# A mixture-of-experts stage rebuilt: rows kept in SBUF, groups of 512 tokens, unsplit fp32 products

**Profiler page.** The page is one execution under the profiler, slowest core; times in us unless marked ns, Lnnn a source line. Parts: engine busy times, 40 slices in busy tenths (PEclk is TensorE's granted clock), DMA queues, the critical chain, the costliest instruction groups (busy, mean ns, idle before and its releaser), DMA issues. The chain is left out here.

```text
span 1709.7 us, 35044 instructions
## 1 busy us (share of the span) xinstructions
PE 1555.7 (91%) x12932; PEld 1423.8 (83%) x12932; DVE 1004.5 (59%) x1895; ACT 834.1 (49%) x1484; POOL 390.4 (23%) x430
## 2 busy tenths in 40 slices
PE   7999999999999999999999977999999978898750
PEld 6999999999999999999999965999999968767650
DVE  4555555555565455555556541888888863553427
ACT  4554645546455464554645532555555533520533
POOL 1110111011111001101111101444444420150657
PEclk9999999999999999999999986999999998755765
DMA  6101100110110110011010016222222114300447
GB/s 214 33 1 32 31 15 15 31 31 0 31 31 0 31 31 19 12 31 31 0 31 25 1 44 178 77 68 71 71 76 75 46 57 137 114 11 5 143 127 246
DMA packets 105307, 94.81 MB, mean 55 GB/s; under 512 B 17792, under 2 KB 103216, under 8 KB 105264
## 3 DMA queue, kind: packets, MB, share of 16 engines
q1 hardware_dynamic: 103728, 90.04, 18.1%
q0 software_dynamic: 1536, 4.20, 0.7%
HBM read 71.15 MB, written 23.07 MB: 55 GB/s over the span
## 5 line engine op out<-in xcount | busy, mean ns | idle before, releaser
L373 PE MATMUL a_ps_out<-a_wvo,a_mix_hi 128*128 128x512 f32 x1024 | 370.8, 397 | 0.9
L615 DVE TENSOR_TENSOR a_mix_lo<-a_ps_mix,a_mix_hi 128x512 fp32r<-128x512 f32 x256 | 175.4, 690 | 227.9 <-ACT a_mix_hi L494 227.0
L419 PE MATMUL a_ps_qk<-a_xT_hi,a_wqk_hi 128*128 128x256 f32 x1024 | 299.0, 292 | 2.2 <-POOL a_xT_lo L289 2.1
L419 PE MATMUL a_ps_qk<-a_xT_hi,a_wqk_lo 128*128 128x256 f32 x1024 | 290.5, 284 | 0.0
L419 PE MATMUL a_ps_qk<-a_xT_lo,a_wqk_hi 128*128 128x256 f32 x1024 | 290.2, 283 | 0.0
L375 PE MATMUL a_ps_out<-a_wvo,a_mix_lo 128*128 128x256 f32 x1024 | 289.1, 282 | 0.0
L466 ACT ACTIVATE carried<-a_ps_qk 128x512 f32<-128x512 f32 x256 | 152.7, 597 | 258.0 <-PE a_ps_qk L419 255.3
L494 ACT ACTIVATE a_mix_hi<-a_ps_mix 128x512 fp32r<-128x512 f32 x256 | 152.2, 595 | 189.3 <-PE a_ps_mix L359 189.3
L373 PEld LDWEIGHTS a_ps_out<-a_wvo,a_mix_hi 128*128 128x128 f32 x1024 | 193.4, 189 | 40.8 <-DVE a_y_and_res L627 3.6
L297 POOL TENSOR_TENSOR a_x_hl<-carried,a_x_hl 64x1024 fp32r<-64x1024 f32 x32 | 77.1, 2410 | 541.4 <-ACT a_x_hl L508 541.3
L419 PEld LDWEIGHTS a_ps_qk<-a_xT_hi,a_wqk_hi 128*128 128x128 f32 x1024 | 196.5, 192 | 4.8 <-issue 2.5
(11 more groups left out here) (263 smaller groups left out, 3307.1 us busy)
## 6 DMA issues: line engine op xcount, KB each, us to landing
carried<-x SPq DMA_DIRECT2D x32, 256.0 KB, 4.2
results<-l_zeros SPq DMA_DIRECT2D x16, 512.0 KB, 3.7
a_xT_raw<-xT SPq DMA_DIRECT2D x16, 256.0 KB, 3.8
a_y_and_res<-x SPq DMA_DIRECT2D x16, 256.0 KB, 2.8
x<-a_y_and_res SPq DMA_DIRECT2D x16, 256.0 KB, 2.2
l_x_nat<-x SPq DMA_DIRECT2D x16, 256.0 KB, 3.0
l_x_res<-x SPq DMA_DIRECT2D x16, 256.0 KB, 2.8
x<-l_y SPq DMA_DIRECT2D x16, 256.0 KB, 2.2
```

The lines of the kernel that those rows point to most:

```text
L373: pe.matmul(ps_out[:, p, :, :], mix_hi[:, j % RING, hp, :], wvo[:, k, :, :], start=start, stop=False)
L419: last = pe.matmul(dst, w, v[:, c, :], start=(n == 0), stop=(n == 3 * KC - 1))
L615: dve.tensor_tensor(lo, src, hi, ALU.subtract).then_inc(mix_lo_done, 1)
```

**Old kernel.**

- median of 3 runs: 1710.73 us (1707.26 to 1713.23)
- the profiled execution: 1711.43 us, its span 1709.7 us
- granted TensorE clock, mean: 0.922
- TensorE matmul busy: 1555.7 us (91%)
- VectorE busy: 1004.5 us (59%)
- ScalarE busy: 834.1 us (49%)
- GpSimd busy: 390.4 us (23%)

**Computes.**

```python
logits = xt @ gate_w.T
scores = jnp.sqrt(jax.nn.softplus(logits))
_, idx = jax.lax.top_k(scores + gate_b, K)             # K = 2 of E = 16 experts
w = jnp.take_along_axis(scores, idx, axis=1)
w = w / jnp.sum(w, axis=1, keepdims=True)
...
pos = jnp.sum(onehot * (jnp.cumsum(onehot, axis=0) - 1), axis=1)
valid = pos < CAP                                      # CAP = 128 rows an expert
...
g = jnp.einsum('ecd,eid->eci', buf, W1); u = jnp.einsum('ecd,eid->eci', buf, W3)
out = jnp.einsum('eci,edi->ecd', jax.nn.silu(g) * u, W2)          # I = 176
y_pairs = out[e, posc] * (w.reshape(-1) * valid)[:, None]
shared = (silu(xt @ Ws1.T) * (xt @ Ws3.T)) @ Ws2.T
x = _layernorm(x + y + shared)
```

**Modification.** The second stage also keeps its normalised rows in SBUF (y_all), and loads the gate and bias ahead. The mixture transposes them from there in groups of 512 tokens, first all groups with their logits; then it multiplies with the shared weights as the stationary operand, so that the gated rows come out transposed. The second shared product and both products of the experts run in plain fp32, without splits. Loops are unrolled, and all results are read back into the space of the transposed rows.

```diff
@@ latent_attention
-                sp.dma_start(out_pairs[:, bass.ds(u * PAIRS, PAIRS), :], y[:, :, :]).then_inc(stored, 16)
+                sp.dma_start(out_pairs[:, bass.ds(u * PAIRS, PAIRS), :], y_all[:, bass.ds(u * PAIRS, PAIRS), :]) \
+                    .then_inc(stored, 16)
...
-            sp.wait_ge(stored, 16 * (UNITS - 2))
-            sp.dma_start(rows_ahead.rearrange("p (n d) -> p n d", d=DIM), out_pairs[:, 0:GROUP, :]).then_inc(next_in, 16)
+            sp.dma_start(gate_raw, gateT.rearrange("(c p) e -> p c e", p=P)).then_inc(next_in, 16)
+            sp.dma_start(bias, gate_b.rearrange("(a e) -> a e", a=1).to_broadcast([P, EXPERTS])).then_inc(next_in, 16)
@@ mixture, SyncE: start and expert weights
-            sp.dma_start(gate_raw[:, :, :], gateT.rearrange("(c p) e -> p c e", p=P)).then_inc(gate_in, 16)
-            sp.dma_start(bias[:, :], gate_b.rearrange("(a e) -> a e", a=1).to_broadcast([P, E])).then_inc(gate_in, 16)
...
-                if not isinstance(e, int) or e >= 6:
-                    sp.wait_ge(w2_lo_done, e - 5)
-                elif e >= 3:
-                    sp.wait_ge(w_lo_done, e - 2)
+                if e >= RAWS:
+                    sp.wait_ge(ex_down, e - RAWS + 1)
@@ mixture, GpSimd: experts
             def fetch(e):
                 if e >= 4:
-                    pool.wait_ge(x_filled, TILES + e - 3)
+                    pool.wait_ge(ex_turned, e - 3)
...
             for e in range(E):
-                if e + 4 < E:
-                    fetch(e + 4)
-                if e + 2 < E:
-
-                    pool.wait_ge(w_lo_done, e + 4)
-                    pool.tensor_tensor(w_ex[:, (e + 2) % 4, 1, W13:WALL], w_raw[:, (e + 3) % RAWS, W13:WALL],
-                                       w_ex[:, (e + 2) % 4, 0, W13:WALL].bitcast(F32), ALU.subtract) \
-                        .then_inc(w2_lo_done, 1)
                 pool.wait_ge(y_copied, e + 1)
                 pool.indirect_dma_start(
                     out=results[:, :], out_offset=bass.IndirectOffsetOnAxis(ap=send_at[:, e:e + 1], axis=0),
...
+                if e + 4 < E:
+                    fetch(e + 4)
@@ mixture, TensorE: shared part
+            def up(g):
+
+                some = slice(BLOCK * g, BLOCK * (g + 1))
+                for j in range(3):
...
+                    for c in range(KC):
+                        for part, v in ((0, 0), (1, 0), (0, 1)):
+                            last = pe.matmul(banks[:, j, :], w_up[:, part, c, j, :], xT[:, v, c, some],
+                                             start=(n == 0), stop=(n == 3 * KC - 1))
...
+            def down(g):
...
+                    for k in range(2):
+                        t = 2 * i + k
+                        for c in range(2):
+                            last = pe.matmul(banks[:, 3 + i, k * DIM:(k + 1) * DIM], h_sh[g % 2][:, c, t * P:(t + 1) * P],
+                                             w_down[:, c, :], start=(c == 0), stop=(c == 1))
...
+            for g in range(GROUPS):
+                logits(g)
+                if g + 2 < GROUPS:
+                    turn_group(g + 2)
...
+            up(0)
+            up(1)
+            down(0)
+            up(2)
+            down(1)
...
@@ mixture, TensorE: experts
+            def turn_x(m):
+
+                pe.wait_ge(ex_landed[m % 4], 16 * (m // 4 + 1))
...
+            def expert_up(m):
...
                 for c in range(KC):
+                    last = pe.matmul(g_bank(m), xT_ex[:, m % 2, c, :], w_raw[:, m % RAWS, c * 2 * INNER:(c + 1) * 2 * INNER],
+                                     start=(c == 0), stop=(c == KC - 1))
...
+            for m in range(E):
+                if m + 1 < E:
+                    turn_x(m + 1)
+                expert_up(m)
+                if m >= 1:
+                    turn_h(m - 1)
+                if m >= 2:
+                    expert_down(m - 2)
```

More of the change, by code:

```diff
@@ L1353, in second_half @@
                 softmax_sum(s + 1, 1)
[L1354 removed]
+                residual(u - 1)
             softmax_start(0, 0)
@@ L1460, in mixture @@
         send_at = sb("send_at", [P, E], mybir.dt.uint32)
[L1463 to L1466, removed]
+        x_ex = routing[:, 0:2, :, :].rearrange("p n t e -> p (n t e)").rearrange("p (n d) -> p n d", d=DIM)
+        xT_ex = sb("xT_ex", [P, 2, KC, P])
+        act_ex = sb("act_ex", [P, 2, INNER])
+        h_ex = sb("h_ex", [P, 2, 2 * P])
+        hT_ex = sb("hT_ex", [P, 2, 2, P])
+        y_slot = sb("y_slot", [P, 2, DIM])
+        back = xT[:, :, :, :].rearrange("p w c t -> p (w c t)").bitcast(F32) \
+            .rearrange("p (g k n d) -> p g k n d", g=GROUPS, k=2, d=DIM)
         stats = sb("stats", [P, 4, 6])
@@ L1470, in mixture, with x_bank, g_bank, h_bank @@
         shift = sb("shift", [P, 2, 4])
[L1472 to L1477, removed]
+        banks = ctx.enter_context(nc.psum_tensor("m_banks", [P, 8, 512], F32))
+        ps_logit = banks[:, 6:8, :].rearrange("p n (t w e) -> p (n t) w e", w=2, e=E)
+        COUNT, PLAN = 5, 7
+        def x_bank(m):
+            return banks[:, 5 + m % 2, 0:DIM]
+        def g_bank(m):
+            return banks[:, m % 2, 0:2 * INNER]
+        def h_bank(m):
+            return banks[:, (2, 7)[m % 2], 0:2 * P]
+        def y_bank(m):
+            return banks[:, 3 + m % 2, 0:DIM]
         w_landed = [sem(f"w_landed{n}") for n in range(RAWS)]
@@ L1480, in mixture @@
         sent = [sem(f"sent{n}") for n in range(2)]
-        back_in = [sem(f"back_in{n}") for n in range(RING)]
+        back_in = [sem(f"back_in{n}") for n in range(4)]
         stored = sem("stored")
@@ new lines, in load_weights @@
+            def load_weights(e):
+                if e == 0:
+                    sp.wait_ge(w_hi_done, 4)
+                    sp.wait_ge(w_lo_done, 3)
+                if e >= RAWS:
+                    sp.wait_ge(ex_down, e - RAWS + 1)
+                for dst, src in weight_parts(w_raw, e % RAWS, W1T[e], W3T[e], W2T[e]):
+                    sp.dma_start(dst, src).then_inc(w_landed[e % RAWS], 16)
+            for e in (1, 2, 3, 0):
+                load_weights(e)
+            for e in range(RAWS, E):
+                load_weights(e)
@@ L1585, in _ @@
[L1585 to L1594, removed]
+                    sp.dma_start(back[:, g, k, :, :], result_tiles[:, k, GROUP * g:GROUP * (g + 1), :]) \
+                        .then_inc(back_in[g % 4], 16)
@@ L1596, in _ @@
+            for g in range(GROUPS):
+                sp.wait_ge(y_done, GROUP * (g + 1))
+                sp.dma_start(out_tiles[:, GROUP * g:GROUP * (g + 1), :], y_all[:, GROUP * g:GROUP * (g + 1), :]) \
+                    .then_inc(stored, 16)
+            sp.wait_ge(stored, 16 * GROUPS)
         @block.gpsimd
@@ L1641, in over_experts @@
                 then(out.unsqueeze(2), tree[:, :, 0:1], tree[:, :, 1:2], ALU.add)
[L1644 to L1647, removed]
-                    .then_inc(w_lo_done, 1)
             pool.wait_ge(chosen_done, 1)
@@ L1719, in inverse_deviation @@
                 pool.tensor_tensor(shift[:, i, :], mean_var[:, i, :, 0], rstd[:, i, :], ALU.mult).then_inc(rstd_done, 1)
-            for i in range(RING):
-                add_choices(0, i)
-                if i:
-                    inverse_deviation(i - 1, (i - 1) % 2)
-            with pool.Fori(1, TILES // GROUP // RING) as v:
-                for i in range(RING):
-                    add_choices(v, i)
-                    inverse_deviation(RING * v + i - 1, (i - 1) % 2)
-            inverse_deviation(TILES // GROUP - 1, 1)
+            for g in range(GROUPS):
+                add_choices(g)
+                if g:
+                    inverse_deviation(g - 1)
@@ L1731, in _, with turn_group @@
+            inverse_deviation(GROUPS - 1)
         @block.tensor
         def _(pe):
-            def turn(bank, landed, src, left=None):
-                if landed is not None:
-                    pe.wait_ge(*landed)
-                if left is not None:
-                    pe.wait_ge(xT_lo_done, left)
+            def turn_group(g):
+                if g >= 2:
+                    pe.wait_ge(xT_lo_done, g - 1)
                 for c in range(KC):
-                    last = pe.transpose(bank[:, c * P:(c + 1) * P], src[:, c * P:(c + 1) * P], ident[:, :])
+                    for t in range(GROUP):
+                        last = pe.transpose(banks[:, 2 * (g % 2) + c, t * P:(t + 1) * P],
+                                            y_all[:, GROUP * g + t, c * P:(c + 1) * P], ident[:, :])
@@ L1754, in logits @@
-            def logits(n, i):
-                pe.wait_ge(xT_lo_done, n + 1)
-                for c in range(KC):
-                    pe.matmul(ps_logit[:, n, :, :], xT_hi[:, i, c, :], gate[:, c, :, :], start=(c == 0), stop=False)
-                    last = pe.matmul(ps_logit[:, n, 0, :], xT_lo[:, i, c, :], gate[:, c, 0, :],
-                                     start=False, stop=(c == KC - 1))
-                last.then_inc(logits_filled, 1)
```

(384 more changed lines are left out.)

382 lines of the change are left out of this document (119 added, 263 removed).

**Estimate beforehand.** The prediction took TensorE to bound the shared part before the change, and a bare copy, send and fetch to lengthen each expert round after it. Sum: 1710.7 - 42 + 68 - some 6 = about 1730 us, range 1692 to 1762.

**After the run.** Change in run time: +0.62%.

The changed kernel took 1720.47 us (median of 4 runs, 1719.76 to 1721.99) beside 1710.88 us of the kernel before: a ratio of 1.0062, 95% interval 1.0046 to 1.0079. It is slower by some 0.6%. The profiled execution took 1719.76 us, its span is 1718.0 us and the mean granted clock 0.932.

A forecast was written before the change was run, and what follows sets the result against it.

The forecast's parts named there:

- net loss of 19 us: Whole kernel: about 1730 us forecast against 1710.7 before, with a chance of 0.70 for slower.
- the loss in the experts: Expert stretch of the last stage: about 150 us, 68 more than before.
- the gain ahead of them: Shared part of the last stage, before the experts: end near 1535, about 42 us earlier, plus some 6 at the seams.
- The bare way: Experts: from the end of a second product over copy, send and fetch to the next turn, uncovered, 5.4 us.
- The round: Experts: one pass of the loop over experts, forecast as twelve rounds of 9.7 us.
- the row it named: Experts: profile row where two fp32 transposes of 128 columns took 0.44 us, used to size TensorE's work at about 3 us.
- the two ends: Experts, outside the twelve rounds: 13 us for the first experts and some 20 us at both ends.
- The shared part: Last stage before the experts, bound by TensorE before the change: end expected near 1535, about 42 us earlier.
- the seams: Last stage: some 6 us saved, a separate term in the sum.
- The pass of turning and logits: Start of the shared part: about 25 us before routing starts, instead of 65 us of mixed work.
- Splits: Shared second product: splits vanish, unsplit fp32 costs TensorE a little more. Experts: all splitting goes.
- The strongest way to be faster: Last stage: TensorE at full clock, shared part ending by 1515, rounds of 8.2 us: about 1695 us; chance of faster 0.23.

**Why the prediction was right, and where its sizes were off.**

**The main cause.** The kernel is slower because GpSimd's loop over the experts now sends the result of expert e before it fetches the rows of expert e+4. With the fetch put back ahead of the send and nothing else changed, the new kernel took 1660.0 us in place of 1720.5, 2.9% below the kernel before; with the fetch moved behind the send in the old kernel, that one took 1769.1 us in place of 1709.0. The order costs about 60 us either way. Everything else in the change together gains about 49 us: by the traces the shared feed-forward gains slightly more than that, and the experts give a few us back.

The forecast had this mechanism. Its net loss of 19 us was measured as 10, because the loss in the experts came out 6 us smaller and the gain ahead of them 5 us larger than forecast; within both, larger errors cancelled, as shown below, so that the closeness of the total is in part luck.

**The bare way.** The prediction said that the way from the end of one second product over copy, send and fetch to the next turn of rows would lie bare in every round, 5.4 us long. It does: a second product ended at 1545.33 and the next turn began at 1550.71, 5.38 us later, round after round. Before, the same chain ran one round earlier and was mostly covered; a turn that waited did so for 1.6 us on average, now for 5.4. The Trainium skill, "DMA: Bandwidth & Descriptors", in its section on the anatomy of a DMA on the gpsimd path, says that "any semaphore wait happens on the issuing sequencer before dispatch". The trace agrees: GpSimd stood idle for 8.2 us for the copied result, and the fetch, which needed nothing of that result, started 0.30 us after the send's end. By the formula in the same section of the Trainium skill a gather of 128 KB would take 2.3 us (2.0 fixed and 0.3 for the bytes, an estimate); measured were 2.8 us from issue to the turn.

**The round.** It was put at 9.7 us and took 10.3 (eleven rounds between the sends at 1536.07 and 1649.66). The bare way was right; TensorE's own work was put at 3 us at full clock and up to 5 at half, and was 5.2 in the early rounds, the upper end, at a granted clock of 0.50: turn 0.69, first product 2.35, turn of h 0.43, second product 1.72, each counted without its overlap with the next. The first round, at a granted clock of 1.00, shows 1.19 us for the same first product, and with the fetch put back one whole set of the four steps took 2.5 us at full clock (1534.61 to 1537.10). The forecast's 3 us was near that, but does not follow from the row it named: 0.44 us for 256 columns would make 5 us for the 2944 columns that the four steps have in the trace. The experts as a whole were put at 150 us and took 144.0: the twelve rounds took 123.9 us in place of 116, the two ends 20.2 in place of 33. So 68 us of loss were forecast and 62 measured.

**The shared part.** This term was mis-sized, more in its pieces than in its total. Its end was forecast some 42 us earlier, with another 6 us at the seams; it came 53 us earlier in all. Two errors work against each other. The pass of turning and logits was put at 25 us and took 40, for its small products went at a granted clock of 0.50, though TensorE was busy for 39 of the 40 us: they followed each other every 0.21 us, and products of the same shapes did so every 0.11 us in the kernel before, at a clock of 1.00. The forecast left some 100 us for the rest, which took 77.8 us at a clock of 0.94.

Before, the stretch from the end of the first pass to the first fetch took 104 us at a clock of 0.53, with TensorE busy for 93.6 of them. It did not hold the same work: the products with the shared W1 and W3 ran in the first pass then, and run in the second stretch now. Taken together, first pass and second stretch fell from 169 to 118 us. Length times granted clock (an estimate of the work, from the windows) fell from 113 to 93 us of full clock, so less work and a better clock each have about half of the gain. That is a reading of these windows; no run changed either alone.

**Splits.** The prediction counted on the splitting's removal for little in the experts, and rightly: with the old order restored, the experts of the new kernel still took 88.6 us, against 81.9 before, though VectorE and ScalarE have less than half the work. So taking that work away did not shorten the stretch; what the longer products and the paired fetches took back of it was not separated. TensorE pays for the unsplit form: a first product in four fp32 pieces takes 2.35 us at a granted clock of 0.50, six split ones took 1.76 at about the same clock (0.55).

**The strongest way to be faster** was full clock throughout, a shared part ending by 1515 and rounds of 8.2 us. The clock came in the second stretch of the shared part, which ended at 1525. In the experts it did not: the granted clock was 1.00 in the first 6.5 us of work and about 0.5 in the working stretches behind the waits of 5.4 us.

**What to carry to other kernels.**

Where one queue issues both the transfers that bring work in and those that take results out, put the prefetch ahead of the wait for the result: an in-order queue that waits for a result withholds everything behind it, here for some 60 us in all. When a loop is rewritten, follow one such queue round the ring and count how many rounds lie between a fetch and its use; four buffers helped nothing here, since each was asked for again only when its rows were the next to be turned. A total that hardly moves may be a large gain and a large loss: compare stage by stage before judging any part of a change.

**What the runs showed of the hardware that was not expected.**

TensorE busy is not TensorE at full clock. In the first pass of the changed kernel the matmuls follow each other almost without a gap (busy for 39.0 of 40 us), and the clock stayed at the lower of its two levels (1.2 of 2.4 GHz) for 40 us. Products of 32 and of 16 columns there both took about 0.21 us from start to start:

```profile
1411.65 0.37 PE L1709 MATMUL m_banks<-m_gate,m_xT 128*128 128x32 f32 x1 [0.76 <-DVE m_xT L1949]
1411.86 0.36 PE L1710 MATMUL m_banks<-m_gate,m_xT 128*128 128x16 f32 x1
1412.07 0.37 PE L1709 MATMUL m_banks<-m_gate,m_xT 128*128 128x32 f32 x1
```

The kernel before mixed small products of the same shapes with wide ones of 352 columns and had 0.89 in its first pass, 1.00 from 1425 us on. There the small ones were 0.11 us apart:

```profile
1440.05 0.26 PE L1757 MATMUL m_ps_y<-m_gate,m_xT_hi 128*128 128x32 f32 x1
1440.16 0.26 PE L1758 MATMUL m_ps_y<-m_gate,m_xT_lo 128*128 128x16 f32 x1
1440.27 0.26 PE L1757 MATMUL m_ps_y<-m_gate,m_xT_hi 128*128 128x32 f32 x1
```

A wait can cost TensorE twice. In the rounds of the changed kernel the granted clock was 1.00 early in the waits, fell to 0.50 before their end, and was 0.50 to 0.56 in the work that followed. With the fetch put back the same 202 matmuls of the experts kept TensorE busy for 55.5 us in place of 71.9.

An indirect fetch of 128 rows took 2.8 us from issue to use where no other send or fetch followed it on the queue (changed kernel), and 3.7 to 4.5 us where a send and mostly a second fetch followed and the weights of two experts were loading (fetch put back). Which of these companions slows it was not separated.
